# Attention and ternary feed-forward layer on eight cores: last layer's two token halves staggered by one weight tile, operand parts laid in order of last use

## The diff under test

1. The last layer runs in 29 steps. In step q the first token half reads weight tile q and then the second half reads tile q-1; so a tile is done with one step after its first use, and a new semaphore releases it, instead of all four tiles of a product when both halves have finished.
2. The parts of the operands T0 and T1 are laid out in the order in which the seven products read them. The tensors that lie in T1's memory are moved: the residual rows and the scales now lie where the parts of the first two or three products are, the rows of the norm where the last ones are.
3. Residual rows and scales are loaded during the last seven products of h2, as soon as their place is read for the last time, and the four tiles of norm rows together after h2's last product. Before, these loads began there too, with the norm's rows, but were spread among the ring's loads of the last layer, the residual rows last.
4. The transposes stand after steps 20, 23, 24 and 27. The third buffer cw, which was not used, is gone.

```diff
@@ tensors
     es_a = ExitStack()
+    xn_tm1 = sb("xn_tm1", [128, 4, 1024], BF16, es_a)
+    xbuf1 = sb("xbuf1", [128, 4, 1024], F32, es_a)
     xn_tm0 = sb("xn_tm0", [128, 4, 1024], BF16, es_a)
     xn_fm0 = sb("xn_fm0", [128, 8, 512], BF16, es_a)
-    xn_tm = [xn_tm0, sb("xn_tm1", [128, 4, 1024], BF16, es_a)]
+    xn_tm = [xn_tm0, xn_tm1]
     xn_fm = [xn_fm0, sb("xn_fm1", [128, 8, 512], BF16, es_a)]
-    xbuf = [sb(f"xbuf{i}", [128, 4, 1024], F32, es_a) for i in range(2)]
+    xbuf = [sb("xbuf0", [128, 4, 1024], F32, es_a), xbuf1]
...
     es_y = ExitStack()
+    yt = [sb(f"yt{i}", [128, 1024], F32, es_y) for i in range(4)]
+    s3b = sb("s3bb", [128, D], F32, es_y)
+    cw = [sb(f"cw{i}", [128, 512], F32, es_y) for i in range(2)]
     sb("xn_tm_y", [128, 4, 1024], BF16, es_y)
     sb("xn_fm_y", [128, 8, 512], BF16, es_y)
     xln = sb("xln", [128, 4, 1024], F32, es_y)
-    yt = [sb(f"yt{i}", [128, 1024], F32, es_y) for i in range(4)]
-    s3b = sb("s3bb", [128, D], F32, es_y)
-    cw = [sb(f"cw{i}", [128, 512], F32, es_y) for i in range(3)]
@@
+    PLACE = {m: at for at, (m, _) in enumerate(PROD)}
+
     def slot(m, k):
-        return 2 + 16 * m + k
+        return 2 + 16 * PLACE[m] + k
@@ sync_prog
-                g.wait_ge(s_fmm, after + 1)
+                ob, oo = (r - NS) // R_BLK, (r - NS) % R_BLK - 256
+                if oo >= 0 and oo % 4 < 3:
+                    g.wait_ge(s_ytile, 21 * ob + oo // 4 * 3 + oo % 4 + 1)
+                else:
+                    g.wait_ge(s_fmm, after + 1)
...
-            if o == 256 + NS - 1:
-
-                g.wait_ge(s_fmm, GA + b * G_BLK + G_W12 + 2 * G_H)
-                if b + 1 < NBLK_D:
-                    for j in range(NXS):
-                        last = max(p for p in range(8 * (b + 2)) if p % NXS == j)
-                        g.wait_ge(s_x2o[j], 16 * (last // NXS + 1))
-            if 256 + NS - 1 <= o < 256 + NS + 7:
-
-                j = o - (256 + NS - 1)
-                for t in ((0, 1), (2,), (3,))[j] if j < 3 and b + 1 < NBLK_D else ():
+            last = 256 + NS - 7
+            if last <= o < last + 2:
+
+                for t in (2 * (o - last), 2 * (o - last) + 1):
+                    rows = x2_sp[b * 512 + t * 128:b * 512 + (t + 1) * 128, :]
+                    g.dma_start(out=yt[t][:], in_=rows).then_inc(s_yin, 16)
+            if o == last + 2:
+                g.dma_start(out=s3b[:], in_=s3_d).then_inc(s_yin, 16)
+            if o == last + 6 and b + 1 < NBLK_D:
+
+                for j in range(NXS):
+                    p_end = max(p for p in range(8 * (b + 2)) if p % NXS == j)
+                    g.wait_ge(s_x2o[j], 16 * (p_end // NXS + 1))
+                for t in range(4):
                     rows = x2_sp[(b + 1) * 512 + t * 128:(b + 1) * 512 + (t + 1) * 128, :]
                     g.dma_start(out=xln[:, t, :], in_=rows).then_inc(s_xln[t], 16)
-                if j == 3:
-                    g.dma_start(out=s3b[:], in_=s3_d).then_inc(s_yin, 16)
-                if j >= 4:
-                    rows = x2_sp[b * 512 + (j - 4) * 128:b * 512 + (j - 3) * 128, :]
-                    g.dma_start(out=yt[j - 4][:], in_=rows).then_inc(s_yin, 16)
@@ tensor_prog
-            for i, (m, _) in enumerate(PROD):
+            for q in range(29):
                 for tp in range(2):
-                    n = n2 + 2 * i + tp
-                    wait_read(g, n - 3)
-                    for k in range(16):
-                        r = b * R_BLK + 256 + i * 4 + k // 4
-                        if k % 4 == 0 and tp == 0:
-                            ring_wait(r)
-                        if n == n2 and k == 0:
-                            wait_sums(g, 48 * b + 47)
-                        if n == n2 and k == 15:
+                    tile = q - tp
+                    if not 0 <= tile < 28:
+                        continue
+                    i, k4 = tile // 4, tile % 4
+                    n, m, r = n2 + 2 * i + tp, PROD[i][0], b * R_BLK + 256 + tile
+                    if k4 == 0:
+                        wait_read(g, n - 3)
+                    if tp == 0:
+                        ring_wait(r)
+                    if tp == 0 and tile == 0:
+                        wait_sums(g, 48 * b + 47)
+                    for k in range(4 * k4, 4 * k4 + 4):
+                        if tp == 0 and i == 0 and k == 15:
                             wait_sums(g, 48 * b + 48)
                         ins = g.matmul(pf[n % 3][:], T0[:, slot(m, k), tp * 128:tp * 128 + 128],
                                        ring[r % NS][:, (k % 4) * 512:(k % 4) * 512 + 512],
                                        start=(k == 0), stop=(k == 15))
-                    ins.then_inc(s_fmm, 1)
-                    if b + 1 < NBLK_D and 9 <= n - n2 < 13:
-                        tile_transposes(NSEQ + b + 1, n - n2 - 9, xn_tm0)
+                    if k4 == 3:
+                        ins.then_inc(s_fmm, 1)
+                    elif tp == 1:
+                        ins.then_inc(s_ytile, 1)
+                if b + 1 < NBLK_D and q in (20, 23, 24, 27):
+                    tile_transposes(NSEQ + b + 1, (20, 23, 24, 27).index(q), xn_tm0)
@@ scalar_prog, gelus
-            g.activation(opnd[:, slot(1, k):slot(2, k) + 1:16, :],
+            g.activation(opnd[:, slot(1, k):slot(2, k) + 1:slot(2, k) - slot(1, k), :],
```

More of the change, by code:

```diff
@@ L1024, in _build_ternary @@
     s_y = sem("y")
+    s_ytile = sem("ytile")
     s_sc = sem("sc")
```

## The computation

```python
def ref(x, Wqk, bqk, Wv, bv, w1, s1, w2, s2, h1, sh1, h2, sh2, w3, s3):   # x (4, 4096, 1024) f32
    x = x + causal_attention(layernorm(x), Wqk, bqk, Wv, bv)             # 16 heads of 64
    tlin = lambda x, w, s: einsum('bsi,oi->bso', x, w) * s               # w in {-1, 0, 1}
    y = layernorm(x)
    h = silu(tlin(y, w1, s1)) * tlin(y, w2, s2)      # w1, w2 (4096, 1024)
    h = gelu(tlin(h, h1, sh1))                       # h1 (4096, 4096)
    h = gelu(tlin(h, h2, sh2))                       # h2 (4096, 4096)
    return x + tlin(h, w3, s3)                       # w3 (1024, 4096)
```

## Baseline

| what | value |
|---|---|
| median of 2 runs | 3008.98 us (3008.86 to 3009.1) |
| the profiled execution's own time | 3010.18 us |
| its span, slowest core (core 0) | 3008.6 us |
| spans of all cores | 2984.1 to 3008.6 us (cores 0 and 3: 3008.6) |
| PE busy (core 0) | 2881.3 us, 96% |
| DVE / ACT / POOL busy | 39% / 40% / 27% |
| mean granted TensorE clock, core 0 | 0.991 |
| HBM traffic | 173 GB/s over the span |

### Its profile

One profiled execution on the slowest core, in us unless ns is written; L12 is line 12 of the kernel. 1 busy time (PEld: TensorE's weight loads), 2 busy tenths in 40 slices (PEclk: granted clock), 3 DMA queues, 4 the chain that ended last, 5 costly groups with the idle time before them and its releaser, 6 DMA issues.

```text
span 3008.6 us, 68059 instructions; the slowest of 8 cores (2984.1 to 3008.6 us)
## 1 busy us (share of the span) xinstructions
PE 2881.3 (96%) x25121; PEld 2078.7 (69%) x25218; DVE 1168.2 (39%) x2949; ACT 1218.5 (40%) x1225; POOL 812.5 (27%) x628
## 2 busy tenths in 40 slices
PE   4879999999999999999999999999999999999999
PEld 2445554588788744788888644788788744888885
DVE  3545553422422355333333354332333355333334
ACT  2345633354454234455555245566566411111110
POOL 3798987788878400000000000000000000000000
PEclk8999999999999999999999999999999999999999
DMA  9778765588778853566555743555555462455555
GB/s 242 236 215 244 218 201 169 164 223 235 230 227 228 229 177 95 138 164 157 154 158 160 217 142 85 141 151 158 149 159 157 132 203 76 143 151 151 151 151 179
DMA packets 348560, 523.70 MB, mean 174 GB/s; under 512 B 30928, under 2 KB 164304, under 8 KB 347216
## 3 DMA queue, kind: packets, MB, share of 16 engines
q1 hardware_dynamic: 322896, 422.73, 50.5%
q0 software_dynamic: 20736, 75.51, 7.9%
q10 hardware_dynamic: 4608, 21.10, 2.0%
HBM read 443.59 MB, written 75.63 MB: 173 GB/s over the span
## 4 chain that ended last, share of the span: by engine, by line
PE 89%; DVE 3%; SPq 3%; DMA 2%; issue 2%; ACT 1%; ACTq 0%; DVEq 0%; another core or an unknown queue 0%
PE pf L1537 52%; PE pf L1556 14%; PE pf L1593 5%; PE psc L1461 5%; PE pav L1434 4%; PE pf L1521 4%; PE pf L1516 2%; SPq L1204 1%; DMA ring<-yc 1%; DMA k_sp<-kst 1%; PE psc L1456 0%; PE pn L1493 0%; PE pt L1483 0%; ACTq L2018 0%; ACT ptb L1968 0%
## 5 line engine op out<-in xcount | busy, mean ns | idle before, releaser
L1537 PE MATMUL pf<-opnd,ring 128*128 128x256 bf16 x14336 | 1609.1, 273 | 8.5 <-DVE opnd L1804 4.5
L1537 PEld LDWEIGHTS pf<-opnd,ring 128*128 128x128 fp8e4 x14336 | 1385.3, 98 | 250.9 <-issue 91.7
L1968 ACT ACTIVATE ptb<-psc,mb 128x2048 bf16<-128x2048 f32 x192 | 377.7, 1967 | 299.1 <-PE psc L1461 298.2
L1556 PE MATMUL pf<-xn_fm,ring 128*128 128x512 bf16 x1986 | 448.4, 380 | 9.1 <-issue 3.4
L1556 PEld LDWEIGHTS pf<-xn_fm,ring 128*128 128x128 fp8e4 x2048 | 195.2, 98 | 255.8 <-issue 31.2
L1973 ACT ACTIVATE ptb<-psc,mb 128x1024 bf16<-128x1024 f32 (+3 forms) x256 | 192.8, 791 | 219.6 <-PE psc L1461 212.7
L2082 ACT ACTIVATE opnd<-cc,c_sh 128x512 bf16<-128x512 f32 x128 | 92.4, 722 | 297.8 <-DVE cc L1876 296.7
L1434 PEld LDWEIGHTS pav<-vb,ptb 128*128 128x128 bf16 x4352 | 179.8, 98 | 41.5 <-issue 17.2
L1593 PE MATMUL pf<-ring,opnd 128*128 128x512 fp8e4 x896 | 197.4, 379 | 10.8 <-DMA ring<-yc 10.8
L1434 PE MATMUL pav<-vb,ptb 128*128 128x65 bf16 x4352 | 191.4, 194 | 11.7 <-DVE ptb L1686 6.0
L2104 ACT ACTIVATE th<-pf,s1h 128x512 f32<-128x512 f32 x128 | 88.0, 687 | 270.8 <-PE pf L1556 269.0
(11 more groups left out here) (92 smaller groups left out, 2065.1 us busy)
## 6 DMA issues: line engine op xcount, KB each, us to landing
ring<-hc SPq DMA_DIRECT2D x512, 256.0 KB, 3.7
ring<-hq SPq DMA_DIRECT2D x384, 256.0 KB, 3.6
qin<-hq POOLq DMA_DIRECT2D x64, 512.0 KB, 7.0
hc<-qsum POOLq DMA_DIRECT2D x64, 512.0 KB, 5.0
ring<-w SPq DMA_DIRECT2D x128, 256.0 KB, 2.8
ring<-yc SPq DMA_DIRECT2D x64, 256.0 KB, 6.3
xbuf<-x_kv ACTq DMA_DIRECT2D x24, 512.0 KB, 9.9
ring<-yq SPq DMA_DIRECT2D x48, 256.0 KB, 3.4
```

The lines of the kernel that those rows point to most:

```text
L1537: ins = g.matmul(pf[n % 3][:, 0:256], ring[r % NS][:, k * 128:(k + 1) * 128], opnd[:, slot(m, k), :], start=(k == 0), stop=(k == 15))
L1556: ins = g.matmul(pf[n % 3][:], ring[r % NS][:, (j * 8 + ic) * 128:(j * 8 + ic + 1) * 128], xn_fm0[:, ic, :], start=(ic == 0), stop=(ic == 7))
L1968: g.activation(buf[:], psc[:], AF.Exp, scale=0.125, bias=bias).then_inc(s_exp, 1)
```

## A guess before measuring

TensorE was taken as the bound, busy 2881.3 of 3008.6 us. On core 0, -8.5 + 4.5 + 0.5 = -3.5 us, about 0 on core 3; with the slowest core deciding about -2.5 us: 3006.5 us, range 2999 to 3013.

## Measured

Change in run time: +0.28%.

The changed kernel is slower. Ratio of its runs to those of the kernel before: 1.0028, 95% interval 1.0019 to 1.0037, which at 3009 us is about 8 us.

A forecast was written before the change was run, and what follows sets the result against it.

The forecast's parts named there:

- Within 2%: Whole kernel: time stays within 2% of before, chance 0.98; faster 0.01, slower 0.01.
- the sign of the small difference: Whole kernel, slowest core deciding: about 2.5 us less than before.
- The stagger gives ring loads more time, so the waits go: Last layer of each block: a tile freed every 1.72 us, each load about 12.8 us to land instead of 7.7.
- Early rows leave 0 to 1.5 us of waiting per block: Last layer's start: residual rows queue ahead of ring tiles, norm rows behind in one piece; 0 to 1.5 us waiting kept.
- the strongest way to the other side: Three blocks: 4.5 MB of rows ahead of ring tiles, 6 us wait each at the ninth tile; 3018 us, within 2%.
- The gain: Waits ahead of the last layers' 896 matmuls: about 8.5 us won on core 0, 5 us on core 3.
- VectorE's late copies cost 4.5 us: Last layer's end: third transposes wait about 0.9 us, next block starts about 1 us later; 1.5 us in three blocks.
- Half a microsecond at the end of the program: Program's end: VectorE finishes the second half 0.5 us later.

## Afterwards

### Why the prediction was wrong

**The outcome.** I forecast 3006.5 us, 2.5 us less than before, in a range of 2999 to 3013 us. The kernel became 0.28% slower (interval 0.19 to 0.37%), about 3017 us. Within 2% was right; the sign of the small difference and the range were not. The loss lies in the last layers of blocks 0, 1 and 2 (a stage: from the layer's first matmul to the next block's first; mean of the eight cores): 156.8 us before, 167.7 us changed. Two causes make it, and both were shown by taking them away:

1. *Row loads issued early put 2 MB of norm rows, late, ahead of a ring tile.* With these rows and the wait for the attention's stores moved six ring loads down, and nothing else changed, the ratio to before fell from 1.0028 to 1.0006 (interval 0.9996 to 1.0017), and the three stages from 167.7 to 158.8 us. This is the larger cause.
2. *Halves that end 1.72 us apart leave VectorE no time for the transposed tiles.* With two PSUM banks for the tiles and the copy ahead of the scaling, block 2's stage, nearly free of waits for weight tiles, fell from 52.6 to 50.8 us; ratio 1.0014 (1.0000 to 1.0028), which alone would not settle it.

With both edits the three stages took 152.8 us, 4.0 us less than the 156.8 us of the kernel before. So the first cause is 8.9 us (167.7 to 158.8), the second 6.0 us (158.8 to 152.8), and the gain of the change without them 4.0 us: 14.9 less 4.0 is the 10.9 us that the stages grew.

**The stagger gives ring loads more time, so the waits go: right by itself.** I forecast that the halves one tile apart leave each ring load 12.8 us to land and so end the waits. With the two halves staggered and the row loads left where they were, waits for tiles were 0.4 us on cores 4 to 7 (3.1 us before), and the time was that of before (ratio 0.9998, 0.9988 to 1.0009).

**Early rows leave 0 to 1.5 us of waiting per block: this step failed.** I reckoned with the rows as one piece of 4.5 MB at the stage's start; in the old trace the norm rows' first loads left 0.7 us after it. But the norm rows wait for the last attention store, and that store came behind the residual rows (in blocks 1 and 2 behind the scales too, 2.5 MB in all): one ring load's issue took 4.36 us instead of 0.33 us, the store left 3.6 us after the stage's start instead of 4.6 us before it, the norm rows 10.4 us after it, and the tenth tile, behind them, was 4.99 us late (core 1, block 1). In the mean of cores and blocks the store left 2.4 us later and took 4.1 us longer to land; in block 2 it left when it did before, and only its landing was later. In the mean of the cores the tenth tile was 2.3 us late in block 0, 3.5 us in block 1 and 0.1 us in block 2, where the queue holds no attention loads and the norm rows left after 4.5 us. Waits rose from 5.9 to 7.7 us a core instead of falling. With only SyncE's wait for the store kept in place and the 2 MB of norm rows moved behind six ring loads, the tile was in time on every core, so the wait alone does not make it late. That the same 2 MB would do no harm if they left on time is not shown by itself: block 2 speaks for it, and so does the kernel with the row loads left in their old places, where they left 0.8 to 1.0 us after the stage's start, but spread among three ring loads. I had named as the strongest way to the other side that norm and residual rows queue in one piece ahead of the ring, at 6 us of waiting in each of three blocks and 3018 us in all. The kind of wait came, but in two blocks, at 2.3 and 3.5 us; that its total lies so near the measured 3017 us is luck, as the late copies make up much of that.

**No term for the clock.** After the long waits TensorE ran at the lower of its two levels for a while: 0.67 of the full clock in the 8 us behind the wait of 4.99 us. In the mean that is 5.1 us at half speed per core; the matmuls in it stand 0.43 us apart instead of 0.215 us, which adds up to 2.3 us a core (part of the 5.1 us passes while TensorE still waits). The Trainium skill, "TensorE: Matmul & The Clock Gate", Part 1: The HAM clock gate, says that the gate sets the clock by how busy the array has been recently; the trace agrees in kind, with 1.00 in the 16.5 us ahead of that wait and 0.67 behind it.

**The gain was also over-sized.** I built the gain on the 10.8 us of waits of core 0 and the 6.9 us of core 3. Core 0 had the most; the mean of the cores, read in the same way, was 4.9 us, and the slowest core was another one in most executions (0 in the profile of before, 1 in that of the changed kernel).

**VectorE's late copies cost 4.5 us: the mechanism right, the size too small by a third.** With the halves 1.72 us apart VectorE has the copies of the transposed tiles ready too late for TensorE. The wait ahead of the third transposes was forecast as 0.9 us and was 0.70 us in block 1, the one at the next block's start 1 us and was 1.31 us. Block 2 without its waits for weight tiles went from 50.2 to 52.5 us, 2.3 us, where the forecast had 1.5 us per block: 6.9 us in three blocks.

**Half a microsecond at the end of the program: right.** 5.3 us from the last matmul's start to the end became 5.8 us.

**The sum**, in the mean of the cores: waits +1.8, half clock +2.3, late copies and what goes with them +6.9 (block 2's, taken three times), end +0.5, together 11.5 us, where the mean span of the profiled executions grew by 11.0 us. The ratio of many runs says 8 us; the waits vary, and another execution with the same loads (the one with copies first) had 6.4 us of waits and 4.3 us at half clock.

### What to carry to other kernels

A load moved earlier is charged to everything behind it in the same in-order queue: follow the queue to the next wait that needs a small transfer to land, and see which weight tiles stand behind it; here six places in the queue were worth 8.9 us of stage time with the same bytes. Ask of a store whose landing releases later loads how long it takes to land behind the loads that you move, and not only when it leaves. When a product's two halves are brought closer together, check the engine that empties them and everything else that it does between them. A gain from waits should be read as the mean of all cores, and long single waits can be dearer than many short ones: here the clock fell only at single waits of over 2 us (and not at all of them).

### What the hardware showed that I had not expected

- Issuing a DMA is not always short. With about 2.5 MB of rows ahead of it, one issue of 256 KB held SyncE for 4.36 us, and everything behind it in SyncE's program waited as well. In this place seven of the eight cores had one of 4.1 to 5.1 us, the eighth one of 2.3 us; the median of all ring loads' issues is 0.33 us in both kernels, and the longest of the kernel before 2.9 us. That the queue was full is argued from this, not measured.
- One wait of 2.2 to 5.2 us was in many cases followed by 3.4 or 6.8 us at half clock. In the last layers of the kernel before that never happened: its waits came in pieces of mostly under 2 us, and its longest single one, 3.0 us, was not followed by half clock. What decides between these cases stays open.
- A small store of 256 KB behind these loads took 6.8 us to land in the stretch around block 1's last layer, where it had taken 3.9 us (core 1, changed kernel and kernel before; in the mean of the cores 10.9 us instead of 5.7 us in block 0):

```profile
x_sp<-xs SPq DMA_DIRECT2D x1, 256.0 KB, 6.8
...
x_sp<-xs SPq DMA_DIRECT2D x1, 256.0 KB, 3.9
```
